# Query and key projections in three single-pass products of high and low parts, and a reordered feed-forward stage

## The chip, the cores and the metric

The kernel runs on all 8 cores of one Trainium2 chip. Every core does the attention and the feed-forward of the first block in full, and its own eighth of the second block. The metric is the device time in microseconds (us) of the slowest core.

PE is TensorE, PEld its weight loads, DVE VectorE, ACT ScalarE, POOL GpSimd, SP SyncE, which issues nearly all DMAs.

## The reference, cut to what matters

```
x = x + ln(attn0(ln(x), wq, wk, wv, wo))    # B=4, T=1024, D=128, 16 heads of 64, rotary, causal
x = x + ln(ffn0(ln(x)))                     # hidden 384: down(silu(gate) * up)
x = x + ln(attn1(ln(x)))                    # 16 heads of 8
x = x + ln(moe(ln(x)))                      # small attention over the batch, 8 experts, top 2

q = x @ wq.T;  k = x @ wk.T                 # the projections that the change touches
```

## The kernel before

**Pairs.** attn0 is done in 32 steps, `pair(g)`: 4 batches by 8 pairs of heads. Two heads of 64 lie in the 128 rows of a tile. A pair has 12 units (`UNITS`, line 66), a block of 128 keys against one or two chunks of 512 queries; the units run (0,1), (0,0), (1,1), (1,0), up to (3,1), (3,0), then (4,1), (5,1), (6,1), (7,1). For each unit PE makes the scores (`scores`, line 522, matmuls of L545), ACT the exponentials (`exponentials`, L1086), PE the weighted values (`weigh`, L571), POOL the sums over keys (`add_keys`, L1391). `scores(g, 5, 1)` writes the same bank as `scores(g, 4, 1)` and so waits for the exponentials of unit (4, 1) (L533).

**Work ahead.** Inside pair g the kernel also prepares later pairs, at places written out by hand in each engine's program. PE: `project(g + 2, 2)`, `(g + 2, 3)` and, at the end, `(g + 3, 0)`, `(g + 3, 1)`, four products for each pair of heads (queries and keys, two chunks of 512 columns each) in fp32 (L481); `visits`, the high-part scores whose row maxima are wanted ahead (L502); `values`; `sum_keys(g - 1)`. DVE: `turn`, the rotary embedding in the stages multiply (L1508 from a bank of `ms`), shuffle (L1562) and add (L1508, `area<-extra`); the maxima (L1598); `query_low_parts` (L1583); `invert_sums` (L1610) and `scale_out`. ACT: `high_part` (L1010), the conversion of the rotated queries or keys to fp32r. A high part in fp32r and the rest of the value, also in fp32r, are how `scores` gets its accuracy: three products of one pass each (L538).

**Banks.** The projections and the visits in `ms` share two banks; a visit starts only when DVE has read both projections out of them.

**The queue of SP.** For each g: `sums_to_rows(g - 1)`; wait until all four stages "add" of pair g + 2 are done; `load_wqk0(g + 3)` (L341, 128 KB); `spread_inverses(g - 1)` (L364, with the loads of L372 into `inv`); `load_wv0(g + 2)`; `max_rows(g + 1)`. The order of this loop (L390 to L402) is not touched.

**Order around unit (3, 0) on ACT** (L1104 to L1109): exponentials (3, 0); every eighth pair `drain_x`; `high_part(g + 2, 1)`, which waits for the fourth add of DVE; then exponentials (4, 1).

**Batches.** In pairs with g % 8 = 5 the next batch's tokens are transposed by PE and copied by ACT to `xT` (L1041). `project_out`, the output projection of the batch before, comes at the end of the pairs with g % 8 = 1 and 2.

**After the pairs.** The feed-forward runs batch by batch: six `gate_up` (L714), `tokens` (L683), `down` (L725). The last batch's output projection (L604, into `ms`) stands between `down(0)` and the gates of batch 1; it waits for the last `scale_out`. In the last batch the core's own queries are transposed (`turn_queries`, L692) before the sixth gate, and their products (L703) come before the second attention's first keys (L821). There ACT normalises tokens, splits the queries, normalises the last down product (POOL adds it, L1436), and then splits the keys; POOL stacks them (L1463), and the first maxima follow (L842).

Of the kernel before, what the change touches and what calls it, by code (L numbers as in the profile page):

```python
# [18 lines left out]
F32 = mybir.dt.float32  # L19
# [16 lines left out]
SLOTS = PAIRS + 3  # L36
# [59 lines left out]
MASK_IN_STEP, PICK_IN_STEP = {2: 2, 7: 3}, {4: 2, 9: 3}  # L96
# [42 lines left out]
def block_program(nc, x_in, early, masks, late, rope, wl0, wffn, wmoe, out):  # L139
    with ExitStack() as ctx:  # L140
# [13 lines left out]
        w0 = sb("w0", [P, 3, P])  # L154
# [20 lines left out]
        with ExitStack() as first:  # L175
            ops0 = first.enter_context(nc.sbuf_tensor("ops0", [P, 14, T], F32R))
            p_more = first.enter_context(nc.sbuf_tensor("p_more", [P, 2, 2, T], F32))
        parts = sb("parts", [P, 16, T], F32R)
# [5 lines left out]
        MR = ops0[:, 12, :]  # L184
        head_rows = [slice(0, 64), slice(64, P)]
# [9 lines left out]
        area = sb("area", [P, 13824 + SLOTS * T])  # L195
# [14 lines left out]
        sums = cut(13312, CH)  # L210
# [9 lines left out]
        sets = [(mv, var, rstd), (cut(11776, 2 * TILES).rearrange("p (n k) -> p n k", k=2), cut(11792, TILES), cut(11800, TILES))]  # L220
# [47 lines left out]
        wide_of = lambda b, k: wide[(2, 0, 2, 0, 1, 0)[k]] if b == 0 else wide[k % 3]  # L268
        xn_of = lambda n, i: y[:, i, :] if n == 1 else xn[:, n % 2, i, :]
        gates_of = lambda b, f: outT[:, (ALL + f) % SLOTS] if b == 0 else hT[:, f]  # L270
# [9 lines left out]
        loaded, x0_loaded, x_loaded = sem("loaded"), sem("x0_loaded"), sem("x_loaded")  # L280
        wqk0_loaded, wv0_loaded, rows0_loaded = sem("wqk0_loaded"), sem("wv0_loaded"), sem("rows0_loaded")
# [57 lines left out]
        def _(sp):  # L339
            def load_wqk0(g):  # L340
                sp.dma_start(w0[:, 0:2].rearrange("p k c -> p (k c)"), wl0[g % PAIRS][:, 0:2 * P]).then_inc(  # L341
                    wqk0_loaded, DMAS)

            def load_wv0(g):
                sp.dma_start(w0[:, 2], wl0[g % PAIRS][:, 2 * P:3 * P]).then_inc(wv0_loaded, DMAS)
# [18 lines left out]
            def spread_inverses(g):  # L364
# [61 lines left out]
        def _(pe):  # L426
# [39 lines left out]
            def transposed_x(b):  # L466

                pe.wait_ge(xn_ready, b + 1)
                for half in range(2):
                    to = take(half, by=(xT_ready, 2 * b + half + 1) if (b, half) != (B, 1) else (turned_done, 1))  # L470
# [4 lines left out]
            def project(g, j):  # L475

                kind, c = divmod(j, CHUNKS)
                if j == 0:
                    pe.wait_ge(wqk0_loaded, DMAS * (g + 1))
                    pe.wait_ge(xT_ready, 2 * (batch_of(g) + 1))  # L480
                nc.tensor.matmul(take(j % 2), w0[:, kind, :], xT[:, batch_of(g) % 2, c * CH:(c + 1) * CH],  # L481
                                 start=True, stop=True).then_inc(full_dve, 1)

            def values(g):
                pe.wait_ge(wv0_loaded, DMAS * (g + 1))
                for k in range(2):
                    to = take(k, by=(values_ready, 2 * g + k + 1))
                    for i in range(4):
                        mm = nc.tensor.matmul(to[:, i * P:(i + 1) * P],
                                              xT[:, batch_of(g) % 2, (4 * k + i) * P:(4 * k + i + 1) * P],  # L490
                                              w0[:, 2, :], start=True, stop=True)
# [66 lines left out]
            def weigh(g, kt, c):  # L558
# [3 lines left out]
                if kt == 0:  # L562
# [4 lines left out]
                    if c == 0 and g > PAIRS and g % PAIRS in (2, 3):  # L567
                        pe.wait_ge(out_drained, 2 * (batch_of(g) - 1) + g % PAIRS - 1)
# [20 lines left out]
            def project_out(b, half):  # L589
# [3 lines left out]
                if b < B - 1:  # L593

                    pe.wait_ge(av_free, 2 * (PAIRS * (b + 1) + half + 1) + 1)
                    pe.wait_ge(rows_ready, PAIRS * (b + 1) + half + 3)
# [17 lines left out]
            def pair(g):  # L614
# [34 lines left out]
                if g > PAIRS and g % PAIRS in (1, 2):  # L649
                    project_out(batch_of(g) - 1, g % PAIRS - 1)  # L650
# [56 lines left out]
            def gate_up(b, k):  # L707
# [3 lines left out]
                if b > 0:  # L711
                    pe.wait_ge(ms_free, 2 * FT * b + k - 2)
# [52 lines left out]
            for half in range(2):  # L765
                project_out(B - 1, half)
            for b in range(1, B):
                for k in range(2 * FT):
                    if k == TOKENS_AT:
                        tokens(b + 1)  # L770
                    if b == B - 1 and k == TOKENS_AT:
                        turn_queries()
                    if (b, k) == (1, 2):
# [3 lines left out]
                down(b)  # L777
            pe.wait_ge(late_loaded, DMAS)
            own_products(0)
# [119 lines left out]
            for b in range(-1, B + 1):  # L899
# [8 lines left out]
                for s in range(STEPS1):  # L908
# [12 lines left out]
                    for j in KEYS1_IN_STEP.get(s, ()) if front else ():  # L921
                        project_keys(b + 1, j)
                    if front and s in VALUES1_IN_STEP:
# [80 lines left out]
        def _(act):  # L1004
# [4 lines left out]

            def high_part(g, n):  # L1010
# [78 lines left out]
            def pair(g):  # L1089
                for kt, c in UNITS:  # L1090
# [3 lines left out]
                    if (kt, c) == (0, 0) and g > PAIRS and g % PAIRS in (2, 3):  # L1094
                        drain_out(batch_of(g) - 1, g % PAIRS - 2)
# [4 lines left out]
                    if (kt, c) == (1, 0) and g > PAIRS and g % PAIRS in (3, 4):  # L1100
                        normalise_out(batch_of(g) - 1, g % PAIRS - 3)
# [16 lines left out]
            drain_x(0)  # L1118
            for n in range(2):
                high_part(0, n)  # L1120
            high_differences(0)
            values(0)
            minus_maxima(0)
            for n in range(2):
                high_part(1, n)
            high_differences(1)
# [61 lines left out]
            normalise_down(0)  # L1188
            for half in range(2):
                normalise_last_out(half)  # L1190
# [874 lines left out]
```

## Time and profile before

| | us |
|---|---|
| median of 3 runs | 1518.51 (1517.66 to 1525.67) |
| the profiled execution: time | 1519.12 |
| the profiled execution: span of its slowest core | 1517.2 |
| spans of the 8 cores | 1512.6 to 1517.2 |
| granted clock of the cores | 0.946 to 0.950 |
| busy in the span: PE, DVE, ACT, POOL | 1347.5, 1064.3, 723.3, 940.8 |

The span goes from the first to the last instruction of the slowest core, core 7; 1.9 us of the execution's time lie around it. A share of busy time says little here, since the stages have different limits: the pairs run up to about 1065 us, the feed-forward up to 1175 us, the second attention up to 1400 us, the rest is the mixture of experts.

### The profile page before, as it was taken

Reading aid. Unit: us, or ns where it says so; the run is one execution under the profiler, and the core shown is the slowest. Engines: PE = TensorE matmul, PEld = TensorE weight load, DVE = VectorE, ACT = ScalarE, POOL = GpSimd, SP = SyncE. Lnnn points to the kernel's source line nnn. Section 1 sums busy time; section 2 is a strip of 40 time slices with the busy share of each in tenths; the row PEclk is TensorE's granted clock in tenths of the full one; section 3 lists DMA queues with packets and bytes.
Section 4 is the critical chain, followed back from the end, with each engine's and each line's share of the span. In section 5 each row is a group of like instructions: output and inputs, shape, how many; then the busy total and the mean of one; then the engine's idle time right before and its main releaser. Section 6 shows DMA issues by size and latency. Waiting matters only on the chain. (4 is left out here: it accounts for less than half of the span.)

```text
span 1517.2 us, 27866 instructions; the slowest of 8 cores (1512.6 to 1517.2 us)
## 1 busy us (share of the span) xinstructions
PE 1347.5 (89%) x10568; PEld 795.6 (52%) x10568; DVE 1064.3 (70%) x1779; ACT 723.3 (48%) x1095; POOL 940.8 (62%) x734
## 2 busy tenths in 40 slices
PE   3699999999999999999999999999898569997396
PEld 1255555555665555665555566555565235553164
DVE  4778888888779888779888867883336575652523
ACT  1154545454445545445545444555445645665032
POOL 2178887888779888679987867998333332420000
PEclk9599999999999999999999999999998689998598
DMA  4000100010000010000010000101040000000000
GB/s 115 4 7 21 40 22 21 22 40 22 21 22 21 25 37 22 21 21 21 25 37 21 21 21 21 38 21 46 15 156 0 0 1 1 1 2 2 0 1 8
DMA packets 19973, 36.38 MB, mean 24 GB/s; under 512 B 3904, under 2 KB 13824, under 8 KB 19456
## 3 DMA queue, kind: packets, MB, share of 16 engines
q1 hardware_dynamic: 19840, 34.59, 8.2%
q8 instruction: 85, 1.39, 0.4%
q14 instruction: 48, 0.39, 0.1%
HBM read 33.50 MB, written 0.52 MB: 22 GB/s over the span
## 5 line engine op out<-in xcount | busy, mean ns | idle before, releaser
L1391 POOL TENSOR_TENSOR area<-area 128x640 f32<-128x640 f32 (+5 forms) x256 | 334.0, 1332 | 3.2 <-ACT area L1086 3.1
L1598 DVE TENSOR_REDUCE mxs<-ms 128x2 f32<-128x1024 f32 (+3 forms) x283 | 237.0, 866 | 75.8 <-PE ms L510 70.3
L545 PE MATMUL st<-ops 64*128 64x512 f32 (+3 forms) x2304 | 276.8, 357 | 13.5 <-ACT area L1086 9.8
L1086 ACT ACTIVATE area<-st 128x1024 f32<-128x1024 f32 (+3 forms) x256 | 197.8, 806 | 185.5 <-PE st L545 102.6
L545 PEld LDWEIGHTS st<-ops 64*128 64x128 f32 x2304 | 197.2, 185 | 136.1 <-issue 109.8
L1508 DVE TENSOR_TENSOR extra<-ms,area 128x1024 f32<-128x1024 f32 x128 | 153.7, 1221 | 68.8 <-PE ms L481 67.9
L571 PE MATMUL av<-area 128*64 128x512 f32 (+3 forms) x1024 | 198.0, 501 | 0.0
L1391 POOL TENSOR_TENSOR area<-area,p_more 128x768 f32<-128x768 f32 (+3 forms) x128 | 173.7, 1377 | 3.3 <-ACT p_more L1086 3.3
L1343 POOL TENSOR_TENSOR rstd<-var,neghalf 128x4 f32<-128x4 f32 (+3 forms) x29 | 33.8, 1164 | 197.6 <-DVE var L1525 181.5
L1006 ACT ACTIVATE ops<-area 128x1024 fp32r<-128x1024 f32 x96 | 101.5, 1057 | 107.4 <-DVE area L1508 77.4
L1598 DVE TENSOR_REDUCE mxs<-st 128x2 f32<-128x1024 f32 (+2 forms) x101 | 121.2, 1204 | 39.1 <-PE st L502 22.8
L481 PE MATMUL ms<-xT,w 128*128 128x512 f32 x256 | 141.1, 658 | 3.3 <-ACT xT L1006 1.7
L1086 ACT ACTIVATE p_more<-st 128x1024 f32<-128x1024 f32 (+2 forms) x128 | 98.9, 806 | 86.2 <-PE st L545 47.6
L502 PE MATMUL ms<-ops 64*128 64x512 f32 (+1 forms) x566 | 111.0, 407 | 16.1 <-ACT area L1006 7.0
L1508 DVE TENSOR_TENSOR area<-extra 128x512 f32<-128x512 f32 x128 | 113.8, 892 | 4.2
L1837 DVE TENSOR_REDUCE mxs<-ms 128x1 f32<-128x512 f32 x128 | 85.4, 688 | 39.3 <-PE ms L842 38.9
L1006 ACT ACTIVATE area<-ms 128x512 f32<-128x512 f32 (+1 forms) x99 | 59.0, 597 | 111.0 <-PE ms L585 77.9
L571 PE MATMUL av<-p_more,area 128*64 128x512 f32 (+3 forms) x512 | 100.2, 498 | 0.0
L1463 POOL TENSOR_TENSOR parts<-parts,area 128x512 fp32r<-128x512 f32 x32 | 40.7, 1277 | 91.1 <-ACT area L1227 90.7
L1562 DVE STREAM_SHUFFLE extra<-extra 128x512 f32<-128x512 f32 x128 | 94.0, 737 | 0.0
L571 PEld LDWEIGHTS av<-area 128*64 128x64 f32 x1024 | 60.8, 136 | 51.2 <-issue 35.0
L1374 POOL TENSOR_TENSOR ops<-area,ops 128x1024 fp32r<-128x1024 f32 x32 | 84.8, 2651 | 2.5 <-ACT ops L1006 2.5
(202 smaller groups left out, 2357.3 us busy)
## 6 DMA issues: line engine op xcount, KB each, us to landing
area<-inverse SPq DMA_DIRECT2D x64, 256.0 KB, 3.9
area<-wmoe SPq DMA_DIRECT2D x8, 514.0 KB, 13.0
w<-wl SPq DMA_DIRECT2D x32, 128.0 KB, 2.1
w<-wl SPq DMA_DIRECT2D x32, 64.0 KB, 1.9
rows<-area SPq DMA_DIRECT2D x128, 2.0 KB
area<-late SPq DMA_DIRECT2D x1, 1622.5 KB, 8.7
x_all<-x_in SPq DMA_DIRECT2D x1, 1536.0 KB, 13.9
area<-rope SPq DMA_DIRECT2D x1, 1024.0 KB, 10.7
```

The source lines that it names most:

```text
L481: nc.tensor.matmul(take(j % 2), w0[:, kind, :], xT[:, batch_of(g) % 2, c * CH:(c + 1) * CH], start=True, stop=True).then_inc(full_dve, 1)
L502: last[h] = nc.tensor.matmul(to[:, h, off:off + width], QH[u][r, i * P:(i + 1) * P], KH[g % 2][r, c * CH:c * CH + width], start=True, stop ...
L545: last[h] = nc.tensor.matmul(st_pair[c][:, h, a - c * CH:CH], k[r], q[r, a:z], start=(kt == 0 and n == 0), stop=(n == len(products) - 1), ...
L571: mm = nc.tensor.matmul(av[h * C0:(h + 1) * C0, a:z], v0[:, g % 2, kt, h * C0:(h + 1) * C0], p0[(TILES * g + kt) % SPARE][:, h, a:z], star ...
L1006: return nc.scalar.activation(dst, src, ACT.Copy)
L1086: nc.scalar.activation(p0[(TILES * g + kt) % SPARE][:, :, a:z], st_pair[c][:, :, a - c * CH:CH], ACT.Exp, scale=SCALE0).then_inc(exps, 1)
L1374: nc.gpsimd.tensor_tensor(DL[g % 2], dk, DH[g % 2].bitcast(F32), ALU.subtract).then_inc(klo_done, 1)
L1391: done = nc.gpsimd.tensor_tensor(total[:, cols], total[:, cols], this[:, cols], ALU.add)
L1508: return nc.vector.tensor_tensor(dst, a, b, op)
L1562: nc.vector.stream_shuffle(turned[:, j % 2, 1], turned[:, j % 2, 1], SWAP).then_inc(dve_own, own.up())
L1598: last = nc.vector.tensor_reduce(columns[:, c if i >= 4 else 2, :, i], source[:, :, off:off + width], AX.X, ALU.max)
L1837: nc.vector.tensor_reduce(mx[:, c, column:column + 1], source, AX.X, ALU.max).then_inc(m_free, 1)
```

## The change

- `project` makes three fp32r products in place of one fp32 product: WH·XH, WH·XL, WL·XH. WH and XH are the high parts of weights and tokens, WL and XL what is left.
- ACT gets `high_weights(g + 3)` in every pair, just after `high_part(g + 2, 1)` and ahead of the exponentials of unit (4, 1); it waits for the load of the raw weights. `drain_x` also writes XH. DVE gets `low_weights(g + 3)` after `query_low_parts(g + 2)`, and `low_tokens` once for each batch. PE waits for `wl_ready` and `xl_ready`; the banks of the transposed tokens are given free by DVE's `low_tokens`, no longer by ACT's copy.
- The raw weights and the sums now lie inside `inv`; so `drain_sums` waits for `scaled`, and the loads of the inverses for `wl_ready`.
- `project_out` comes one pair earlier (g % 8 = 0 and 1), with what follows it on ACT, DVE and POOL.
- The last output projection stands among the gates of batch 1, a half before the third gate and a half before the fourth. The orders of the normalisations, masks and picks in the feed-forward change. `turn_queries` comes after the last `down`, and the own products come after the first two key products.

```diff
 def load_wqk0(g):
-    sp.dma_start(w0[:, 0:2].rearrange("p k c -> p (k c)"), wl0[g % PAIRS][:, 0:2 * P]).then_inc(
+    if g > 4:
+        sp.wait_ge(scaled, g - 4)
+    sp.dma_start(raw_weights, wl0[g % PAIRS][:, 0:2 * P]).then_inc(
         wqk0_loaded, DMAS)
...
 def spread_inverses(g):
...
+    sp.wait_ge(wl_ready, min(g + 5, ALL))
     sp.wait_ge(inv_stored, DMAS * (g + 1))
...
 def project(g, j):
     kind, c = divmod(j, CHUNKS)
     if j == 0:
-        pe.wait_ge(wqk0_loaded, DMAS * (g + 1))
-        pe.wait_ge(xT_ready, 2 * (batch_of(g) + 1))
-    nc.tensor.matmul(take(j % 2), w0[:, kind, :], xT[:, batch_of(g) % 2, c * CH:(c + 1) * CH],
-                     start=True, stop=True).then_inc(full_dve, 1)
+        pe.wait_ge(wl_ready, g + 1)
+        pe.wait_ge(xl_ready, 2 * (batch_of(g) + 1))
+    to, cols = take(j % 2), slice(c * CH, (c + 1) * CH)
+    for n, (w, x) in enumerate(((WH, XH), (WH, XL), (WL, XH))):
+        mm = nc.tensor.matmul(to, w[:, kind, :], x[:, cols], start=(n == 0), stop=(n == 2))
+    mm.then_inc(full_dve, 1)
...
-    if g > PAIRS and g % PAIRS in (1, 2):
-        project_out(batch_of(g) - 1, g % PAIRS - 1)
+    if g >= PAIRS and g % PAIRS in (0, 1):
+        project_out(batch_of(g) - 1, g % PAIRS)
...
-    for half in range(2):
-        project_out(B - 1, half)
     for b in range(1, B):
         for k in range(2 * FT):
...
-            if b == B - 1 and k == TOKENS_AT:
-                turn_queries()
+            if b == 1 and k in (2, 3):
+                project_out(B - 1, k - 2)
...
         down(b)
+    turn_queries()
     pe.wait_ge(late_loaded, DMAS)
-    own_products(0)
...
+def high_weights(g):
+    act.wait_ge(wqk0_loaded, DMAS * (g + 1))
+    copy(WH.rearrange("p k c -> p (k c)"), raw_weights).then_inc(wh_ready, 1)
...
 def drain_sums(g):
     act.wait_ge(full_act, full.next())
     if g > 0:
-        act.wait_ge(sums_loaded, 4 * DMAS * g)
+        act.wait_ge(scaled, g)
...
 def drain_x(b):
...
+        if b < B:
+            copy(XH[:, half * CH:(half + 1) * CH], bank[half]).then_inc(xh_ready, 1)
...
     if (kt, c) == (3, 0) and g + 2 < ALL:
         high_part(g + 2, 1)
+    if (kt, c) == (3, 0) and g + 3 < ALL:
+        high_weights(g + 3)
...
 for b in range(1, B):
+    if b > 1:
+        normalise_ffn_tokens(b + 1)
     for k in range(2 * FT):
         if k == TOKENS_AT:
             drain_tokens(b + 1)
-        if b == B - 1 and k == TOKENS_AT:
-            turn_queries()
         gate(b, k)
         if k == 1:
-            normalise_ffn_tokens(b + 1)
-        if k == 2 and b > 1:
             normalise_down(b - 1)
+        if b == 1 and k == 1:
+            normalise_ffn_tokens(2)
+        if b == 1 and k in (2, 4):
+            normalise_last_out(k // 2 - 1)
...
-    if b < 0:
-        normalise_ffn_tokens(B + 1)
-        split_queries(0)
...
+    if b < 0 and s == 1:
+        split_queries(0)
...
-    if b < 0 and s == 0:
+    if b < 0 and s == 2:
+        normalise_ffn_tokens(B + 1)
+    if b < 0 and s == 3:
         normalise_down(B - 1)
...
+def low_weights(g):
+    dve.wait_ge(wh_ready, g + 1)
+    low, high_part = (w.rearrange("p k c -> p (k c)") for w in (WL, WH))
+    tt(low, raw_weights, high_part.bitcast(F32), ALU.subtract).then_inc(wl_ready, 1)
+
+def low_tokens(b):
+    for half in range(2):
+        cols = slice(half * CH, (half + 1) * CH)
+        dve.wait_ge(xh_ready, 2 * b + half + 1)
+        tt(XL[:, cols], bank[half], XH[:, cols].bitcast(F32), ALU.subtract).then_inc(xl_ready, 1)
...
     if g > 0:
         invert_sums(g - 1)
+    if g % PAIRS == PAIRS - 3 and batch_of(g) + 1 < B:
+        low_tokens(batch_of(g) + 1)
     visits(g + 1, 8)
     visits(g + 2, 0)
     if g + 2 < ALL:
         query_low_parts(g + 2)
+    if g + 3 < ALL:
+        low_weights(g + 3)
```

## Rows read from the trace of the kernel before

**Rows 1.** Windows view, half the pair stage: PE, PEld, DVE, ACT, POOL busy, clock, DMA.

```profile
545.00:1030.00 485.00, 473.90 (x3999) 279.19 (x3997) 394.11 (x543) 241.43 (x350) 396.21 (x302) 1.00 0.09 24
```

**Rows 2.** Timeline, PE, pair 14: start, length in us, instructions, idle before.

```profile
511.67 1.98 PE L481 MATMUL ms<-xT,w 128*128 128x512 f32 x4
513.58 1.50 PE L545 MATMUL st<-ops 64*128 64x512 f32 x12
...
515.33 0.50 PE L502 MATMUL ms<-ops 64*128 64x512 f32 x2 [0.15 <-DVE extra L1508]
...
518.92 1.12 PE L481 MATMUL ms<-xT,w 128*128 128x512 f32 x2
519.97 1.32 PE L545 MATMUL st<-ops 64*128 64x512 f32 x12
...
528.42 0.96 PE L545 MATMUL st<-ops 64*128 64x512 f32 x6
529.22 0.20 PE L550 MATMUL st<-mask_ops 64*128 64x64 bf16 x2
...
531.55 0.69 PE L545 MATMUL st<-ops 64*128 64x384 f32 x6
```

**Rows 3.** Timeline, DVE, pair 14.

```profile
523.49 1.48 DVE L1508 TENSOR_TENSOR area<-extra 128x512 f32<-128x512 f32 x1
524.89 1.22 DVE L1508 TENSOR_TENSOR extra<-ms,area 128x1024 f32<-128x1024 f32 x1
...
528.37 0.68 DVE L1508 TENSOR_TENSOR area<-extra 128x512 f32<-128x512 f32 x1
...
533.02 1.28 DVE L1508 TENSOR_TENSOR ops<-area,ops 128x1024 fp32r<-128x1024 f32 x1
```

**Rows 4.** Timeline, ACT, pair 14.

```profile
529.09 1.06 ACT L1006 ACTIVATE ops<-area 128x1024 fp32r<-128x1024 f32 x1 [1.92 <-DVE area L1508]
530.05 1.01 ACT L1086 ACTIVATE p_more<-st 128x1024 f32<-128x1024 f32 x1
```

**Rows 5.** Timeline, SP, pair 14.

```profile
529.08 0.33 SPq L341 DMA_DIRECT2D w<-wl  x1
...
531.50 1.13 SPq L372 DMA_DIRECT2D area<-inverse  x2
```

**Rows 6.** Source view, L341, the loads of query and key weights.

```profile
DMA to landing us min/median/max: 1.9/2.1/7.7
```

**Rows 7.** Timeline, ACT, FFN: a copy of 256 columns.

```profile
1164.64 0.38 ACT L1006 ACTIVATE area<-st 128x256 f32<-128x256 f32 x1 [4.02 <-PE st L692]
```

**Rows 8.** Groups by form, ACT: busy us, mean ns, idle before.

```profile
L1006 ACT ACTIVATE xT<-ms 128x512 f32<-128x512 f32 x11 | 6.0, 596 | 19.1 <-PE ms L942 10.1 <-PE ms L472 8.9
```

**Rows 9.** Timeline, PE, the last pair: a wait.

```profile
1055.65 1.24 PE L545 MATMUL st<-ops 64*128 64x512 f32 x12 [1.70 <-ACT area L1086]
```

**Rows 10.** Windows view, PE, behind that wait: PE busy, granted clock, DMA.

```profile
1057.00:1059.00 2.00, 2.00 (x8) 0.54 0.10 16
```

**Rows 11.** Groups by form, PE: output projections in the pair stage.

```profile
L604 PE MATMUL av<-cst,area 128*128 128x128 f32 x384 | 43.8, 275 | 0.0
```

**Rows 12.** Timeline, PE, feed-forward stage and the stage after it.

```profile
1091.98 17.48 PE L604 MATMUL ms<-cst,area 128*128 128x128 f32 x128 [4.06 <-DVE area L1508]
...
1138.07 1.06 PE L683 MATMUL av<-cst,area 128*128 128x128 f32 x8 [1.96 <-ACT y L1052]
1138.97 3.49 PE L714 MATMUL ms<-xT,extra 128*128 128x512 f32 x4
...
1163.94 0.66 PE L692 MATMUL st<-cst,area 128*128 128x128 f32 x2 [4.39 <-DVE area L1508]
...
1167.81 6.48 PE L725 MATMUL av<-extra,area 128*128 128x128 f32 x48
...
1188.79 0.76 PE L842 MATMUL ms<-parts 128*128 128x512 f32 x1
```

**Rows 13.** Timeline, POOL, before the first maxima of the second attention.

```profile
1183.77 2.35 POOL L1436 TENSOR_TENSOR x_all<-x_all,y 128x1024 f32<-128x1024 f32 x1 [5.49 <-ACT y L1052]
```

More of the change, by code:

```diff
@@ L35 @@
 ALL = B * PAIRS
-SLOTS = PAIRS + 3
+SLOTS = PAIRS + 2
 FFN = 384
@@ L177, in block_program @@
             p_more = first.enter_context(nc.sbuf_tensor("p_more", [P, 2, 2, T], F32))
+            first.enter_context(nc.sbuf_tensor("area_below_weights", [P, 13312], F32))
+            halves = first.enter_context(nc.sbuf_tensor("halves", [P, 4, P], F32R))
+            first.enter_context(nc.sbuf_tensor("area_below_tokens", [P, SLOTS * T], F32))
+            XL = first.enter_context(nc.sbuf_tensor("tokens_low", [P, T], F32R))
         parts = sb("parts", [P, 16, T], F32R)
@@ L209, in block_program @@
         inv = cut(12288, T)
-        sums = cut(13312, CH)
+        sums, raw_weights = inv[:, 0:CH], inv[:, CH:CH + 2 * P]
         outT = cut(13824, SLOTS * T).rearrange("p (k t) -> p k t", k=SLOTS)
@@ L469, in transposed_x @@
                 for half in range(2):
-                    to = take(half, by=(xT_ready, 2 * b + half + 1) if (b, half) != (B, 1) else (turned_done, 1))
+                    to = take(half, by=((xl_ready, 2 * b + half + 1) if b < B else (turned_done, 1) if half else (xT_ready, 2 * B + 1)))
                     for i in range(4):
@@ L711, in gate_up @@
                 if b > 0:
-                    pe.wait_ge(ms_free, 2 * FT * b + k - 2)
+                    pe.wait_ge(ms_free, 2 * FT * b + k - (1 if b == 1 or (b == 2 and k < 2) else 2))
                 for r in range(2):
@@ L922, in _ @@
                         project_keys(b + 1, j)
+                    if b < 0 and s == 0:
+                        own_products(0)
                     if front and s in VALUES1_IN_STEP:
@@ L1118, in _ @@
             drain_x(0)
+            high_weights(0)
             for n in range(2):
@@ L1122, in _ @@
             values(0)
+            high_weights(1)
             minus_maxima(0)
@@ L1125, in _ @@
                 high_part(1, n)
+            high_weights(2)
             high_differences(1)
@@ L1413, in _ @@
             for g in range(ALL):
-                if g > PAIRS and g % PAIRS in (4, 5):
-                    add_out(batch_of(g) - 1, g % PAIRS - 4)
+                if g > PAIRS and g % PAIRS in (3, 4):
+                    add_out(batch_of(g) - 1, g % PAIRS - 3)
                 for kt in range(1, TILES):
@@ L1424, in _ @@
                     key_low_parts(g + 2)
-                if g > PAIRS and g % PAIRS in (2, 3):
+                if g > PAIRS and g % PAIRS in (1, 2):
                     roots_and_shifts(4)
@@ L1652, in _ @@
             dve.wait_ge(consts_done, 3)
+            low_tokens(0)
+            low_weights(0)
             turn(0, *TURN_ORDER)
@@ L1655, in _ @@
             visits(0, *range(len(VISITS)))
+            low_weights(1)
             turn(1, *TURN_ORDER)
@@ L1658, in _ @@
             visits(1, *range(EARLY_VISITS))
+            low_weights(2)
             turn(2, (0, 0), (0, 1))
@@ L1661, in _ @@
             for g in range(ALL - 1):
-                half_out = g > PAIRS and g % PAIRS in (2, 3)
+                half_out = g > PAIRS and g % PAIRS in (1, 2)
                 next_tokens = g % PAIRS == PAIRS - 4 and batch_of(g) + 1 < B or g == ALL - 2
@@ L1768, in _, with last_out_moments @@
             negated_moments(TILES)
-            for half in range(2):
+            def last_out_moments(half):
                 dve.wait_ge(full_dve, full.next())
@@ L1779, in _ @@
                 for k in range(2 * FT):
+                    if b == 1 and k in (2, 3):
+                        last_out_moments(k - 2)
                     gated(b, k)
-                    if b == B - 1 and k == 1:
-                        pick_own(1)
-                    if b == B - 1 and k == 2:
-                        own_tokens(0)
+                    if b > 1 and k == 4:
+                        pick_own(b - 2)
+                if b == B - 1:
+                    own_tokens(0)
                 ffn_statistics(b + 2)
```

63 lines of the change are left out of this document (31 added, 32 removed).

## The prediction

> **What bounds the kernel now.** I read the windows view by stage first. In half the pair stage, PE is busy 473.9 of 485.0 us at a granted clock of 1.00, which is the 2.4 GHz level, while DVE is at 394.1, POOL at 396.2 and ACT at 241.4 [rows 1]. So a pair of heads costs what PE's instruction list costs, and there are 32 pairs. Any wait on PE is lost at once: PE has no slack in which to hide it. Next I read the timelines of one pair, number 14, on each engine, because they tell which engine is late for which at each place [rows 2 to 5]. The reader should see that PE runs from matmul to matmul, with a gap of 0.15 us in front of one visit [rows 2]. DVE and ACT run a little ahead of PE. At last I read the timeline of the feed-forward stage, where PE does stand still, for 4.06, 1.96 and 4.39 us [rows 12].
>
> **The projections.** An fp32 product of 512 columns keeps PE for 1.05 us (from 518.92 to the next matmul at 519.97), two in a row for 1.91 us (511.67 to 513.58) [rows 2]. Three single-pass products of 512 columns are to be seen in the scores of unit (4, 1): six matmuls, the two heads side by side in the rows, from 528.42 to 529.22, 0.80 us [rows 2]. The new projection makes three such passes over all 128 rows; I take 0.80. That is 0.25 less for each of the two lone ones and 0.31 less for the two in a row: 0.81 us less PE work in a pair. The Trainium skill (TensorE: Matmul & The Clock Gate, Back-to-back issue gap) has matmuls follow one another at their column count over 2.4 GHz plus 2.5 ns. By that, three would take an estimated 0.65 us and a pair would be relieved of about 1.4; the row with three passes in 0.80 holds a start-up that this leaves out, and I go by the row.
>
> Not all of the 0.81 arrives. The visit at 515.33 waits for DVE's multiply [rows 2], and DVE can begin that only when the first of the two projections is done; I count half of the 0.31. The third projection's 0.25 passes on. The fourth's is lost: DVE is still in the add at 523.49, which takes 1.48 us where the same add takes 0.68 at 528.37, and its multiply follows at 524.89 without a gap, and frees the bank at 526.11, which the next visit needs [rows 3]. Allowing something for the long add, a pair gains 0.30 us by the time of the last add; bounds 0.15 (only the first) and 0.81 (all).
>
> **The new wait on ACT.** This term decides. The last add of DVE ends at 528.37 + 0.68 = 529.05 [rows 3]. It releases two things at once: ACT's high part at 529.09 [rows 4] and SP's load of the weights of pair g + 3 at 529.08 [rows 5]. Before, ACT went on to the exponentials at 530.05 [rows 4], and PE's scores of unit (5, 1), which need them, came at 531.55 [rows 2]: 2.50 us after the add. Now `high_weights` stands between, and waits for the load. A load lands 1.9 us after its issue at the least, 2.1 in the median, 7.7 at the most [rows 6]; for the mean I take 2.25. Then comes a copy of 256 columns, 0.38 [rows 7], of which some 0.3 count since ACT's instructions overlap by 0.1, then the exponentials with 1.01 [rows 4], and 0.1 for PE to start. Sum: 529.05 + 0.03 + 2.25 + 0.3 + 1.01 + 0.1 = 532.74, against 531.55. The wait costs 1.19 us, less the 0.30 gained before it: **0.9 us more for each pair**. Nothing behind it gives that back, since what follows on PE is in the same order and as long as before; ACT, DVE and POOL just move along. Queued behind the waiting ACT instruction are the exponentials (4, 1) and the copy of `av`; for them wait PE's scores, and POOL's sums, which have the slack of rows 1. Bounds for a pair: 1.9 landing and all of 0.81 gained gives 0.0; a landing of 3.0 and 0.15 gained gives 1.8. There are 29 such pairs (g + 3 < 32); 26 at 0.9 are +23.4.
>
> In the three pairs with g % 8 = 5, ACT makes two further copies of 512 columns, 0.60 each [rows 8], and DVE two subtractions of 0.68 (as the add at 528.37, [rows 3]), before the banks are free for the next visit. The second subtraction ends about 1.6 us after the place where that visit stands now, and such a gap may cost clock (below): 2.5 each, +7.5; bounds 3 and 12.
>
> **Small terms.** DVE's `low_weights`, 256 columns, follows the operation at 533.02 [rows 3], in the time that PE's new wait leaves it: nothing, and 0.4 a pair if that cover is gone. The loads of the inverses on SP now wait for `low_weights`: they move from 531.50 [rows 5] to about 534.5, and the loads of the values' weights and of the maxima queue behind them. What needs them (`scale_out` and the next pair's first scores) comes some 5 us later: nothing. `drain_sums` now waits for the scaling of two pairs back, which DVE does before this pair begins: nothing. At the start, two copies and three subtractions enter the first chain and faster projections leave it; with the last two pairs, which only gain, I count 0, bounds -2 and +3. The earlier `project_out` moves equal work by a pair: nothing.
>
> **Feed-forward.** Two gates of batch 1, about 1.9 us each as the two products of 511.67 to 513.58 [rows 2], fill the wait of 4.06 for the last `scale_out` [rows 12]: -3.6. The 128 matmuls behind it took 17.48 us, 0.137 each, where 384 of the same form took 43.8, 0.114 each [rows 11, 12]; without the wait ahead I expect the latter: -2.9. The tokens wait 1.96 us for ACT's normalisation of the down product, twice (one stands in rows 12); ACT now does it a gate earlier: -3.9. The four matmuls at 1138.97 took 3.49 where the same form takes 1.98 [rows 2, 12], so this wait also cost 1.5. The own queries' 4.39 goes behind the last down product and is covered by it: -4.4, and another -1.5 as they too are followed by slow gates. That is -17.8 by the end of the last down product, now 1167.81 + 6.48 = 1174.3. From there to the first maxima it is 14.5 us, to 1188.79 [rows 12]. Before them POOL must add the last batch, and this waits for ACT [rows 13]. ACT now comes to that normalisation only after four key splits and the query splits; I set 5 us aside for it, with no row for that order; bounds 0 and 11. Net **-13**, bounds -18 and -7.
>
> **Sum.** 1519.12 (the profiled execution) + 23.4 + 7.5 - 13 = 1537.0. The median of the runs is 0.6 lower than that execution: 1536.
>
> **Rivals.** (a) *The weights are there in time, or PE takes the delay elsewhere: faster.* It decides at 530.05, where ACT's high part ends: a load that lands within 1.0 us of its issue costs nothing but the copy. Then all 31 pairs could gain 0.81, -25, with -13: 1480. Against it is the least landing of 1.9 [rows 6]; for it only that a timeline read may miss a slack. (b) *The wait is there, but smaller terms fall well:* DVE catches up, so that 0.81 is gained, and the pair pays 0.35: +10, +3 for the three pairs, -18: 1514. The 0.15 gap at 515.33 speaks for a DVE that is nearly in time, the fourth multiply against it [rows 2, 3]. (c) *The clock falls too.* After PE had waited 1.70 us at 1055.65 in the last pair, the granted clock was 0.54 on average from 1057 to 1059, mostly the 1.2 GHz level [rows 9, 10], and a fall cost 1.5 us above. In the pairs PE would wait a little over 1 us each time, and longer with a late load. If two pairs of three pay 1.5, that is +29: 1565. The Trainium skill (TensorE: Matmul & The Clock Gate, HAM oscillation — how this bites in real kernels) describes such a loop, where a wait for a transfer in each round has every round start at the low clock. Whether these waits suffice, the trace of before does not show.
>
> **How the numbers follow.** My forecast has 0.60, (a) 0.15, (b) 0.12, (c) 0.13. With the bounds of its terms the forecast's own range is 1520 to 1553. 8 in 10 needs (b) and most of (c) as well: 1508 to 1562; (a) and the far end of (c) are left out. What a measurement of this kernel can tell from no change is about 0.5%, 7.6 us: faster is below 1511, slower above 1526. Faster: 0.15 and 0.05 of (b), 0.20. Same: 0.07 of (b) and 0.05 from the forecast's low edge, 0.12. Slower: 0.68.
>
> **What would show it.** Right: in each pair PE idles some 1 us before the scores of unit (5, 1), released by ACT's exponentials; ACT idles about 1.1 us ahead of a copy of 256 columns, released by the load; a pair's period grows by 0.9 us; a projection is three matmuls in 0.8 us; from the first output projection to the first maxima of the second attention the time falls by about 13. Wrong: no gap before those scores, or a shorter period than before, and rival (a) holds. A granted clock under 1.00 in the pair stage would mean (c).

## The result, and the profile after

The change makes the kernel slower. The median of four runs is 1587.01 us; against the kernel before, run beside it, the ratio is 1.043, 95% interval 1.038 to 1.048. The prediction had the sign, but its time (1536) is 51 us short and its range ended at 1562. Runs in which the cores of one die ran at a lower clock throughout are left out of the ratios, here and below.

The profiled execution took 1587.15 us, 68.0 more than the one before. Its slowest core is core 1 with a span of 1585.2; the others span 1561.0 and more, where before all eight lay within 4.6 us. The 68.0 split up by four places in PE's timeline, each kernel's slowest core against the other's: to the second of the 32 maxima transposes (PE's small matmul on `mxs`, one for each pair) +0.4, from there to the last one (the pair stage) 1021.0 against 943.6, **+77.4**, from there to the first maxima of the second attention 138.4 against 149.1, **-10.7**, and behind it +0.9. The loss is in the pairs.

The windows view of the stretch of [rows 1], on core 1 after (PE, PEld, DVE, ACT, POOL busy, clock, DMA):

```profile
545.00:1030.00 485.00, 442.96 (x3752) 268.52 (x3750) 407.72 (x523) 232.58 (x340) 367.15 (x278) 0.99 0.09 23
```

PE was busy for 473.90 of 485.0 us; it now is for 442.96. A stage that PE filled has become one in which PE waits. For whom, the view of waits says, for 100 to 1000 us (us in total, times, the longest):

```profile
ACT halves L1022 <- DMA area<-wl: 23.6, 23, 1.3
PE st L561 <- DMA ops<-mrows: 22.9, 24, 1.6
...
PE ms L518 <- DVE extra L1534: 20.2, 46, 1.5
...
PE st L561 <- ACT area L1108: 17.0, 27, 1.1
...
PE st L561 <- ACT p_more L1108: 8.8, 14, 0.9
```

The first row is the wait that the prediction was about. The second was not in it at all: scores wait for the maxima rows, 24 times, 0.95 us each. One pair of the changed kernel on PE, which answers to [rows 2] (a period of 32.1 us, where a pair took 30.2):

```profile
548.88 0.50 PE L561 MATMUL st<-ops,ones_row 64*128 64x512 f32 x2 [0.82 <-DMA ops<-mrows]
...
551.14 0.50 PE L497 MATMUL ms<-ops,halves 128*128 128x512 f32 x1
551.48 0.39 PE L497 MATMUL ms<-tokens_low,halves 128*128 128x512 f32 x1
551.71 0.62 PE L497 MATMUL ms<-ops,halves 128*128 128x512 f32 x2
552.17 0.40 PE L497 MATMUL ms<-tokens_low,halves 128*128 128x512 f32 x1
552.40 0.40 PE L497 MATMUL ms<-ops,halves 128*128 128x512 f32 x1
552.73 1.49 PE L561 MATMUL st<-ops 64*128 64x512 f32 x12
...
554.64 0.49 PE L518 MATMUL ms<-ops 64*128 64x512 f32 x2 [0.32 <-DVE extra L1534]
...
558.23 0.50 PE L497 MATMUL ms<-ops,halves 128*128 128x512 f32 x1
558.56 0.39 PE L497 MATMUL ms<-tokens_low,halves 128*128 128x512 f32 x1
558.79 0.40 PE L497 MATMUL ms<-ops,halves 128*128 128x512 f32 x1
559.12 1.31 PE L561 MATMUL st<-ops 64*128 64x512 f32 x12
...
565.56 0.38 PE L518 MATMUL ms<-ops 64*128 64x256 f32 x2 [0.45 <-DVE extra L1534]
...
571.87 0.79 PE L561 MATMUL st<-ops 64*128 64x384 f32 x6 [0.86 <-ACT p_more L1108]
```

Add up the brackets: 0.82 for the rows, 0.32 and 0.45 for DVE's multiplies (before 0.15 in all, [rows 2]), 0.86 for the exponentials. The two projections in a row take 1.59 (551.14 to 552.73), a lone one 0.89 (558.23 to 559.12): PE's work shrinks by 0.32 + 0.16 + 0.16 = 0.64 a pair. DVE's brackets grew by 0.62. So 0.82 + 0.62 + 0.86 - 0.64 = 1.7 of the 1.9.

Why the rows come late is seen on SP and DVE. SP, answering to [rows 5]:

```profile
543.64 1.15 SPq L386 DMA_DIRECT2D area<-inverse  x2
544.83 0.56 SPq L358 DMA_DIRECT2D w<-wl  x1
545.43 1.40 SPq L368 DMA_DIRECT2D ops<-mrows  x2
```

and DVE ahead of it:

```profile
542.35 1.22 DVE L1534 TENSOR_TENSOR halves<-area,halves 128x256 fp32r<-128x256 f32 x1
543.50 1.21 DVE L1635 TENSOR_REDUCE mxs<-st 128x2 f32<-128x1024 f32 x1
```

`low_weights` ends at 543.57, the inverse's loads follow at 543.64, and the maxima rows at 545.43, although ACT had written them at 543.29 (a copy of 0.25 at 543.04). Before, in the timelines of pair 14, the inverse's loads were out of the way at 531.50, ACT wrote the rows at 535.09 and SP issued their loads at once:

```profile
534.98 0.33 SPq L345 DMA_DIRECT2D w<-wl  x1
535.35 1.40 SPq L355 DMA_DIRECT2D ops<-mrows  x2
```

PE needed them at 539.65, 4.30 after the issue. By the semaphore's records in the trace the last of the rows had landed 2.54 after the issue (median 2.56 on this core), so there were 1.75 us of slack. Two things use it up. The issue now comes 1.9 later after ACT's copy, since SP is busy for 1.15 us with the inverse's loads and 0.56 with the one of the values' weights right ahead. And the rows, queued right behind these loads, land 0.9 later after their issue than before: PE resumes at 548.88, 3.45 after it (median of the landings 3.47 on core 1). 1.9 + 0.9 - 1.75 = 1.05, where the bracket says 0.82 and the mean is 0.95.

### The profile page after: what moved, and what is told of

Same layout as the page of the kernel before. It is cut to its first block and busy times, and to the rows that moved or that the text cites. A ratio compares the mean times of both kernels' runs of the same rounds, so it can differ in the third digit from the quotient of the medians.

```text
span 1585.2 us, 28230 instructions; the slowest of 8 cores (1561.0 to 1585.2 us)
## 1 busy us (share of the span) xinstructions
PE 1352.9 (85%) x10696; PEld 817.3 (52%) x10696; DVE 1148.6 (72%) x1819; ACT 745.5 (47%) x1135; POOL 942.0 (59%) x734
## 5 line engine op out<-in xcount | busy, mean ns | idle before, releaser
L561 PE MATMUL st<-ops 64*128 64x512 f32 (+3 forms) x2304 | 283.5, 364 | 32.6 <-ACT area L1108 23.1
L587 PE MATMUL av<-area 128*64 128x512 f32 (+3 forms) x1024 | 202.0, 510 | 0.0
L1369 POOL TENSOR_TENSOR rstd<-var,neghalf 128x4 f32<-128x4 f32 (+3 forms) x29 | 42.4, 1462 | 196.2 <-DVE var L1551 182.5
L1534 DVE TENSOR_TENSOR area<-extra 128x512 f32<-128x512 f32 x128 | 118.2, 926 | 4.2
L497 PE MATMUL ms<-ops,halves 128*128 128x512 f32 x256 | 109.6, 450 | 5.5 <-DVE halves L1534 5.4
L1410 POOL COPY area<-area 128x128 f32<-128x128 f32 x42 | 12.6, 300 | 154.9 <-ACT area L1022 143.9
L856 PE MATMUL ms<-parts 128*128 128x512 f32 x128 | 66.1, 543 | 32.1 <-POOL parts L1489 15.7
```

The source lines that it names most:

```text
L497: mm = nc.tensor.matmul(to, w[:, kind, :], x[:, cols], start=(n == 0), stop=(n == 2))
L561: last[h] = nc.tensor.matmul(st_pair[c][:, h, a - c * CH:CH], k[r], q[r, a:z], start=(kt == 0 and n == 0), stop=(n == len(products) - 1), ...
L587: mm = nc.tensor.matmul(av[h * C0:(h + 1) * C0, a:z], v0[:, g % 2, kt, h * C0:(h + 1) * C0], p0[(TILES * g + kt) % SPARE][:, h, a:z], star ...
L856: nc.tensor.matmul(next_bank((m_free, 2 * H1 * b + j + 1)), queries1[:, b, n, g, :], keys1[:, b % 2, n, c * CH:(c + 1) * CH], start=True, ...
L1534: return nc.vector.tensor_tensor(dst, a, b, op)
```

## The experiments

Ten experiments ran, one of them a repeat. The table stands ahead so that they can be compared. A pair is the time from one maxima transpose to the next, counted from 0; "ordinary" are numbers 1 to 4, 6 to 8, 14 to 16 and 22 to 24 of each core, 104 in all, away from the output projections and the tokens. A fall is a pair, of the 30 behind number 0, in which the granted clock was at its lower level for over 0.5 us. The column "ordinary pair" has the ordinary ones without a fall, "with a fall" the ordinary ones with it; "-" means that none had it. Times are medians of a kernel's runs; the periods are of one profiled execution each, medians over all cores.

```
kernel           median us   ratio [95%]             ordinary pair   with a fall   falls per core
before           1518        -                       30.2            -             0
after            1587        1.043 [1.038, 1.048]    32.1            34.0          0 to 8
own_buffer       1557        1.023 [1.019, 1.027]    31.1            -             4 to 7
early_load       1575        1.035 [1.031, 1.039]    31.3            33.4          4 to 12
both_gone        1531        1.007 [1.005, 1.009]    30.0            -             3 to 5
rows_first       1601        1.056 [1.054, 1.058]    31.1            34.6          10 to 13
no_low_weights   1514        0.998 [0.996, 0.999]    30.0            -             0 to 2
low_on_pool      1515        0.997 [0.996, 0.999]    30.0            33.6          0 to 7
one_product      1536        1.012 [1.011, 1.014]    29.5            31.1          13 to 16
wait_alone       1558        1.026 [1.023, 1.029]    31.3            33.8          2 to 6
fp32 (again)     1508        0.993 [0.992, 0.995]    30.2            -             0
```

**own_buffer** takes SP's wait away without a race: the weights get a buffer that the inverses don't share. (With it goes SP's wait for `scaled` ahead of the load of the weights.)

```diff
-        sums, raw_weights = inv[:, 0:CH], inv[:, CH:CH + 2 * P]
+        sums = inv[:, 0:CH]
+        raw_weights = sb("raw_weights", [P, 2 * P])
...
-                if g > 4:
-                    sp.wait_ge(scaled, g - 4)
...
-                sp.wait_ge(wl_ready, min(g + 5, ALL))
```

> The raw weights get 256 columns of their own outside the buffer of the inverses, so SP no longer waits for DVE's low part before it issues the loads of the inverses and, behind them, the maxima rows. ACT still waits for the load of the weights. Theory 1 (two waits share the loss; the queue of SP holds about 1 us a pair of it): the wait of PE for the maxima rows goes, the wait before the scores of unit (5, 1) stays at about 0.9 us, the pair falls from 32.2 to about 31.3 us, the time from 1587 to about 1557. Theory 2 (the extra work of DVE, 1.4 us a pair for the low part of the weights, is what holds PE): above 1575.

1557.32, as expected. No wait for the rows is left, and ACT's wait stays. The SP of a pair:

```profile
560.00 1.13 SPq L384 DMA_DIRECT2D area<-inverse  x2
564.49 0.33 SPq L357 DMA_DIRECT2D w<-wl  x1
564.86 1.40 SPq L367 DMA_DIRECT2D ops<-mrows  x2
```

The inverse's loads are 4.5 us ahead of the others again, and the rows land 2.55 us after their issue, as before the change. The ordinary pair is 31.1: 0.9 above before, which is what the prediction gave for a pair with ACT's wait alone.

**early_load** takes ACT's wait away: own buffer (that part of the edit is as above), and the load is issued at the head of SP's loop, 24 us before ACT's copy (567.78 and 592.06 on core 7) in place of 2.1. SP's wait for `low_weights` ahead of the inverse's loads stays.

```diff
             for g in range(ALL):
+                if g + 3 < ALL:
+                    sp.wait_ge(wl_ready, g + 3)
+                    load_wqk0(g + 3)
                 if g > 0:
                     sums_to_rows(g - 1)
-                if g + 3 < ALL:
-                    sp.wait_ge(rope_done, 2 * CHUNKS * (g + 3))
-                    load_wqk0(g + 3)
```

> Raw weights in a buffer of their own and their load issued ahead of the sums, most of a pair before ACT needs them; SP still waits for DVE's low part before the loads of the inverses. Theory 1: ACT's wait for the load goes and with it the 0.9 us before the scores of unit (5, 1); the wait for the maxima rows stays at about 1 us, or shrinks somewhat where the low part of the weights comes earlier; about 31.3 us a pair, about 1560 in all. Theory 2: above 1575.

1575.1, so the expectation of about 1560 missed. PE now reaches the scores with the rows 1 us sooner and waits longer for them (the view of waits, 100 to 1000 us, on core 7):

```profile
PE st L560 <- DMA ops<-mrows: 35.8, 26, 2.1
```

35.8 us where it was 22.9. Part of what one wait gives back the other takes, and the clock falls more often.

**both_gone** takes both away (the two edits together).

> Both edits together: load early, own buffer, no wait on SP for the low part. Theory 1: both waits go, and what is left is the gain of the products less the multiply waits: 30.0 to 30.4 us a pair and, with 11 us from the feed-forward, 1500 to 1520 in all, at or a little below the kernel before. Theory 2 (DVE holds PE): still 31.5 us a pair or more, above 1555.

1531.14, back by 56 us, but not under before, and 11 above the end of what was expected. The ordinary pair is 30.0. With after 32.1, own_buffer 31.1 and early_load 31.3 this is a square: each wait costs 0.8 to 1.3 us a pair whether the other is there or not. What remains are the multiplies (0.31 and 0.45 a pair, as after) and the special pairs: those with the tokens take 35.6 to 37.0 (medians over the cores) in place of 31.4. And in a pair behind the two output projections PE waits long for DVE (core 5), and the pair takes 32.6 to 34.0:

```profile
429.44 0.50 PE L516 MATMUL ms<-ops 64*128 64x512 f32 x2 [2.58 <-DVE extra L1532]
```

**rows_first** leaves the buffers as the change has them and moves only SP's order: values' weights and maxima rows ahead of the wait for `low_weights`.

```diff
...
+                    load_wv0(g + 3)
...
+                    max_rows(g + 2)
                 if g > 0:
                     sp.wait_ge(scaled, g)
                 sp.wait_ge(wl_ready, min(g + 5, ALL))
```

> The changed kernel with one thing moved on SP: the load of the values' weights and the two loads of the maxima rows are issued ahead of SP's wait for the low parts of the weights (and so ahead of the loads of the inverses). Nothing else is changed, no buffer is added. Theory (SP's wait for low_weights holds up the maxima rows queued behind it, and PE waits 1 us a pair for them): the gap ahead of the matmul with ones_row is gone, ACT's wait for the weights stays, a pair falls from 32.3 to about 31.1 us, and the time from 1587 to about 1557, as with the weights in a buffer of their own. Rival (what that buffer took away was SP's other wait, for the scaling of an earlier pair, or the order of the landings): the gap stays at 0.5 us a pair or more, and the time is 1575 or above.

1600.68 where about 1557 was expected: slower than the change itself, though the gap at `ones_row` is gone and the ordinary pair without a fall is 31.1, as expected. SP's wait for `scaled` is still there, so it was not what own_buffer got rid of; and the rows, now ahead of the inverse's loads, land 2.5 us after their issue. What came in its place stands in the timelines of PE and DVE of one pair (core 2) and in the windows over it and over the next:

```profile
587.80 0.50 PE L522 MATMUL ms<-ops 64*128 64x512 f32 x2 [2.37 <-DVE extra L1538]
```

```profile
582.02 3.37 DVE L1538 TENSOR_TENSOR area<-area 128x1024 f32<-128x1024 f32 x1 [1.28 <-DMA area<-inverse]
```

```profile
588.00:593.00 5.00, 5.00 (x23) 1.10 (x22) 3.48 (x6) 0.01 (x1) 0.00 (x0) 0.66 0.02 3
620.00:625.00 5.00, 4.61 (x27) 1.77 (x29) 4.11 (x9) 2.19 (x4) 0.29 (x2) 1.00 0.01 2
```

Now the inverses are the last in the queue. `scale_out` waits 1.28 us for them, then takes 3.37, the multiply behind it is late, PE waits 2.37, and the granted clock is 0.66 over the next five us, part of them at the 1.2 GHz level: this pair takes 34.5. Neither of the two places in SP's queue that were tried lets this wait go for nothing; my expectation left out who stands behind the inverses.

**no_low_weights** is both_gone without `low_weights` on DVE from pair 3 on (SP's and PE's waits for it are changed to match); what is left out of the computation stands in its expectation.

```diff
-                if g + 3 < ALL:
-                    low_weights(g + 3)
```

> The kernel with both waits gone, and from pair 3 on DVE leaves out low_weights, so that the low parts of the weights of pair 2 stand in for those of all later pairs (left out of the computation: the difference of the weights and their rounded part). PE has the same matmuls. Theory (with both waits gone DVE sets the pace: its 1.4 us for low_weights are why the pairs after project_out take 32.6 to 34.0 in place of 30.2): the waits of 2.6 us for the multiply are gone from those pairs, an ordinary pair goes from 30.0 to 29.7, and the time from 1531 to about 1512. Rival (PE's products and the tokens' high and low parts are what is left, and low_weights is hidden): 1526 or above.

1514.11, 17 less. The pairs behind the output projections are at 30.0 and 30.4 again, and those with the tokens fall from 35.6 to 37.0 down to 33.0 to 34.5; the ordinary pair stays at 30.0, so the 29.7 was wrong: there `low_weights` fell in slack of DVE's.

**low_on_pool** is both_gone with this operation on POOL, nothing left out.

```diff
+                    if kt == 6 and g + 3 < ALL:
+                        pool.wait_ge(wh_ready, g + 4)
...
+                        nc.gpsimd.tensor_tensor(low, raw_weights[:], high_part.bitcast(F32), ALU.subtract).then_inc(wl_ready, 1)
```

> The kernel with both waits gone, where POOL makes the low parts of the weights in place of DVE, ahead of its differences of the keys; nothing is left out. POOL stands idle for 4.4 us a pair after the keys' low parts. Theory (DVE is what the pair waits for, POOL has the room): as with low_weights left out, 1510 to 1518, no waits of 2.6 us in the pairs after project_out, an ordinary pair at 30.0. Rival (POOL's and DVE's tensor_tensor hold each other up, or POOL's later key parts make PE wait): 1526 or above. Either way it does not come under the 1508 of the fp32 projections.

1515.28 (the profiled execution took 1534, with seven falls on core 0; its core 2, without one, spans 1509.0). As expected. What keeps it above the fp32 version (1508) on core 2 is mostly the three pairs with the tokens, 1.8 longer each. On POOL the operation takes half of DVE's 1.36 us (groups by form: busy us, mean ns):

```profile
L1444 POOL TENSOR_TENSOR halves<-raw_weights,halves 128x256 fp32r<-128x256 f32 x29 | 21.2, 731 | 0.0
```

**one_product** is both_gone with the high parts' product alone.

```diff
-                for n, (w, x) in enumerate(((WH, XH), (WH, XL), (WL, XH))):
+                for n, (w, x) in enumerate(((WH, XH),)):
...
```

> The kernel with both waits gone, where a projection is one product, of the high parts alone (left out: the two products with a low part; DVE and ACT still make the low and high parts). PE has 8 matmuls of 512 columns less in a pair, about 1.9 us. Theory (in the pairs PE waits for DVE's multiplies, so that less work in the projections gives nothing back): the period stays within 0.3 us of 30.0, the waits for the multiply grow by 1.5 us a pair or more, and the time is 1522 to 1533. Rival (PE bounds the pair as before the change): 1.9 us for each of 31 pairs come back, 1472 to 1485.

1535.75, 3 above the expected end: with 1.9 us less PE work in a pair it is no faster than with all three. The ordinary pair without a fall is 29.5, 0.5 shorter (0.2 more than the theory allowed), and the waits for the multiplies, 0.76 a pair in both_gone, are 2.2 (core 3):

```profile
527.84 0.51 PE L516 MATMUL ms<-ops 64*128 64x512 f32 x2 [0.79 <-DVE extra L1532]
538.76 0.38 PE L516 MATMUL ms<-ops 64*128 64x256 f32 x2 [1.37 <-DVE extra L1532]
```

PE's waits for DVE take up most of what its shorter program gives back, and the clock now falls in half of the pairs.

**wait_alone** adds to the fp32 projections (below) only ACT's wait and copy.

```diff
                         high_part(g + 2, 1)
+                    if (kt, c) == (3, 0) and g + 3 < ALL:
+                        high_weights(g + 3)
```

> The version with fp32 projections (1508) and, added to it, only ACT's wait for the load of the next weights with its copy of 256 columns, at the place where the change has it; the copy is read by nobody. This is the term that the prediction put at 1.19 us a pair. Theory (the wait costs 1.1 us a pair by itself, as the pair of 31.1 against 30.0 without it): an ordinary pair goes from 30.2 to 31.3, PE waits about 1 us for ACT's exponentials in each, and the time is 1535 to 1545, more by 1.5 to 3.5 us for each fall of the clock that comes with it. Rival (most of it came from the three products or from DVE's low parts beside it): an ordinary pair under 30.7 and a time under 1522.

1558.07. The ordinary pair is 31.3, as expected, from the one wait (ACT, then PE, core 7):

```profile
316.97 0.42 ACT L1018 ACTIVATE halves<-raw_weights 128x256 fp32r<-128x256 f32 x1 [1.02 <-DMA raw_weights<-wl]
```

```profile
318.36 0.79 PE L557 MATMUL st<-ops 64*128 64x384 f32 x6 [0.83 <-ACT area L1102]
```

The time is 13 us above 1545, for which the expectation had allowed 1.5 to 3.5 us for each fall: an ordinary pair with a fall takes 2.5 more, and the slowest core had six falls. Against the fp32 version the pairs beside and behind the output projections and those with the tokens lose 1.0 to 4.3 (medians over the cores, falls included).

**fp32_products** keeps the feed-forward part and the other moves, and has the projections in fp32 as before, with the weights in a buffer of their own.

```diff
-                for n, (w, x) in enumerate(((WH, XH), (WH, XL), (WL, XH))):
-                    mm = nc.tensor.matmul(to, w[:, kind, :], x[:, cols], start=(n == 0), stop=(n == 2))
+                nc.tensor.matmul(take(j % 2), raw_weights[:, kind * P:(kind + 1) * P],
+                                 xT[:, batch_of(g) % 2, c * CH:(c + 1) * CH], start=True, stop=True)
```

> The projections are fp32 products again, with no high and low parts of weights and tokens; the rest is as in the changed kernel, the earlier output projections, the feed-forward's new order and the wait of the sums included. Theory 1: the whole loss belongs to the projections: pairs at 30.2 us as before, 1508 in all (11 less than before from the feed-forward). If the earlier output projections or the new wait of the sums cost something, it is above 1519.

Two of its four runs can be used, 1506.52 and 1507.45, too few for an interval, so it ran again in more rounds.

> The version with the projections in fp32 as before the change, and all the rest of the change kept, measured again in more rounds: if the loss lies in the projections alone and the feed-forward part gives what its trace showed (11 us), 1507, a ratio of 0.992 to 0.994 to the kernel before. Rival (the 11 us of one execution were chance): 1515 or above.

1508.08, a ratio of 0.993 (0.992 to 0.995). It beats both kernels. All periods are those of before, no clock falls, and only the feed-forward stage is shorter.

## Why the prediction was wrong

**The step that failed** is in the small terms: the loads of the inverses on SP "move from 531.50 [rows 5] to about 534.5, and the loads of the values' weights and of the maxima queue behind them. What needs them [...] comes some 5 us later: nothing." The queue was seen, its price was not read. The rows have 4.30 us from their issue to the matmul that needs them, of which the landing took 2.54: the slack was 1.75, not 5. The delay of the issue is 1.9, and the landing right behind the inverse's loads takes 0.9 longer; the second part could not be read from the trace of before, where 3.85 us lay between the two issues. SP's wait costs 1.0 us an ordinary pair (32.1 to 31.1), and 1587 - 1557 = 30 us in the runs. On the mean of the eight cores the profiled executions differ by 19 (1572.1 and 1552.8); the rest of the 30 is the slowest core's lead over that mean, 13 us with its eight falls in the changed kernel, 4 in own_buffer.

The time of `low_weights` was off too: it was to be over by 534.5, 5.4 us after the last add; it is over 7.3 after it (568.35 to 575.66). One reason is its own length, "nothing, and 0.4 a pair if that cover is gone". It takes 1.36 on average (groups by form, after):

```profile
L1534 DVE TENSOR_TENSOR halves<-area,halves 128x256 fp32r<-128x256 f32 x32 | 43.6, 1363 | 0.0
```

The first three, ahead of the pairs, have no POOL instruction beside them and take the 0.4 that the prediction had:

```profile
69.26 0.41 DVE L1534 TENSOR_TENSOR halves<-area,halves 128x256 fp32r<-128x256 f32 x1
```

The next pair shows what those in the pairs spend the rest on, POOL above and DVE below:

```profile
571.89 3.48 POOL L1417 TENSOR_TENSOR area<-area,p_more 128x512 f32<-128x512 f32 x2 [0.62 <-ACT p_more L1108]
```

```profile
574.17 1.49 DVE L1534 TENSOR_TENSOR halves<-area,halves 128x256 fp32r<-128x256 f32 x1
```

It starts in the middle of a POOL operation that ends at 575.37, and ends 0.29 later, at 575.66. All 29 in the pairs, on this core and on core 0, take 1.22 to 1.49 and end 0.28 or 0.29 after a POOL instruction: they stood still until POOL was done. The Trainium skill (SBUF — State Buffer, Who interferes with whom) states this: a DVE instruction with two inputs in SBUF contends with a POOL instruction that reads SBUF, and one waits for the other's whole instruction. The trace agrees, and the long add of 1.48 in [rows 3], which the prediction took note of without asking why, has two such inputs too; it ends 0.55 after a POOL instruction that ends at 524.42.

**ACT's wait: mechanism and size right.** Predicted 3.69 us from the last add to the scores of unit (5, 1) against 2.50 before; after, it is 571.87 - 568.35 = 3.52. ACT's row, answering to [rows 4]:

```profile
568.39 1.06 ACT L1022 ACTIVATE ops<-area 128x1024 fp32r<-128x1024 f32 x1 [2.25 <-DVE area L1534]
570.49 0.42 ACT L1022 ACTIVATE halves<-area 128x256 fp32r<-128x256 f32 x1 [1.04 <-DMA area<-wl]
570.81 1.01 ACT L1108 ACTIVATE p_more<-st 128x1024 f32<-128x1024 f32 x1
```

The term by itself was 1.19, wait_alone measured 1.1; the net of 0.9 a pair is own_buffer's +0.9.

**The projections: nearly right.** 0.64 less PE work in a pair instead of 0.81, since three passes take 0.89, not 0.80. In the rows above the first and the last matmul of a group take 0.33 or 0.34 to the next one's start, those between 0.23. The Trainium skill (TensorE: Matmul & The Clock Gate, Back-to-back issue gap) gives the spacing that the prediction quotes for an isolated matmul; an estimated 0.216 by it is near those in the middle, and the trace does not agree at the ends of a group. Of the 0.64, 0.2 arrive with both waits gone: DVE's multiplies take the rest, as the prediction argued for the fourth.

**The three pairs with the tokens: the wait right, the term short.** The wait for the second subtraction is 1.54 three times (predicted 1.6). But the sum had 2.5 for each of these pairs in all, so 33.9; measured is 35.1 without a fall, and 35.8 to 36.7 on core 1, where each had one.

**The clock.** Rival (c) had it fall in two pairs of three, and the forecast counted no fall outside the three pairs. It falls in 0 to 8 of 30. This makes most of the spread between the cores: those with at most one fall span 1561 and 1562, the one with 8 spans 1585. With the pairs around the output projections it is also why the expected totals were too low for early_load and rows_first, where the ordinary pairs without a fall came out as expected. The Trainium skill (TensorE: Matmul & The Clock Gate, HAM oscillation — how this bites in real kernels) has a loop in which the wait for a transfer brings the low clock back in each round. Here the waits of each pair are shorter and don't: in own_buffer, with 0.8 us before the scores of every pair, no ordinary pair of 104 had a fall. The case followed closely, in rows_first, came behind a wait of 2.37. In own_buffer and both_gone, 70 of 73 falls on all cores are in the pairs with the tokens and in those right behind the output projections; on cores 0 and 5 each of these has one wait of PE of 2.3 to 2.6 us, for DVE, and no other pair one over 1.5.

**Pairs beside the output projections** were counted as ordinary. Those beside lose as much as these (on core 1 38.6 against 36.8), but the first behind them loses 3.0 (33.2 against 30.2). DVE has the statistics of the output there as well, and both_gone against no_low_weights shows that `low_weights` is what it has no room for.

**The sum.** The pairs cost 77.4 on core 1 where the prediction had 30.9. By kinds of pairs, against the same core of fp32_again: 13 ordinary ones 32.5 (the sum had 11.7), three with the tokens 14.3 (7.5), three behind the output projections 9.3 (2.7), ten others 21.8 (9.0), the rest nothing. In the runs: 56 us go with the two waits (1587 to 1531), 17 more with `low_weights` on DVE (1514), and 6 more with the rest of the split (1508).

**Feed-forward: right.** -17.3 up to the end of the last down product (predicted -17.8), and 6.6 given back behind it (predicted 5): net -10.7, where the forecast was -13. The last down product, and the first maxima, which wait 15.73 for POOL, answering to [rows 12]:

```profile
1229.16 5.62 PE L741 MATMUL av<-extra,area 128*128 128x128 f32 x48 [0.93 <-ACT xT L1022]
```

```profile
1255.90 1.19 PE L856 MATMUL ms<-parts 128*128 128x512 f32 x2 [15.73 <-POOL parts L1489]
```

What stays open: which waits make the clock fall after the change. Its ordinary pairs are alike on all cores, and core 0 and core 2 had at most one fall where core 1 had eight. And the pieces of its pair leave 0.2 us that I can't place.

## What to carry to other kernels

When a step is made to wait in a queue, take each transfer behind it and read its slack from the trace: the time of its use less the time of its issue, less the landing. Allow for a longer landing if it will now stand right behind a large transfer (here 0.9 us). "Some us later" is no slack, and moving the waiting step further back can pick another victim, as it did here. And a part that PE bounds by a few per cent is bounded by the next engine after the first few tenths: here 0.6 us less PE work a pair bought 0.2, and 1.9 us less again bought 0.5 and nothing in the total, with the clock falling in half of the pairs.

## What was not expected of the hardware

Subtracting 256 columns took DVE 0.41 us with POOL at rest, 1.46 on average beside POOL's work (1.36 over all 32), and POOL itself 0.73. The load of the values' weights, 64 KB, landed 1.9 us after its issue in the median before; right behind the inverse's two loads it takes 3.8, and in own_buffer, 4.5 us behind them, 1.8. The maxima rows behind it landed 2.5 to 2.6 us after their issue before and in own_buffer (medians of the cores), and 3.1 to 3.5 in the changed kernel, right behind 512 KB of inverses. A shorter PE program with more waits (one_product) was slower than a longer one, 1536 against 1531.
